# A perceiver block on one core: the gated layer as one stage with its last weight split early, and TensorE multiplying constants while it waits

**Trace summary.** The page is one execution under the profiler, slowest core; times in us unless marked ns, Lnnn a source line. Parts: engine busy times, 40 slices in busy tenths (PEclk is TensorE's granted clock), DMA queues, the critical chain, the costliest instruction groups (busy, mean ns, idle before and its releaser), DMA issues. The chain is left out here.

```text
span 1637.9 us, 24039 instructions
## 1 busy us (share of the span) xinstructions
PE 1536.0 (94%) x8272; PEld 896.8 (55%) x8272; DVE 1305.4 (80%) x3141; ACT 1157.9 (71%) x2188; POOL 259.6 (16%) x274
## 2 busy tenths in 40 slices
PE   7999999999999999999999999998967779889898
PEld 6666666666666644444444444444645455644776
DVE  4777777777777689999999999998878786597442
ACT  4666666666666599999999999994857356577431
POOL 6223322432243500000000000002000220410000
PEclk9999999999999999999999999999988769979899
DMA  7533334343433695655555555625200361542320
GB/s 213 173 130 128 141 117 136 122 148 111 143 115 132 195 204 123 179 122 129 125 127 128 129 129 128 146 65 190 103 18 10 90 157 48 133 114 66 96 92 26
DMA packets 111622, 199.84 MB, mean 122 GB/s; under 512 B 11881, under 2 KB 18057, under 8 KB 110990
## 3 DMA queue, kind: packets, MB, share of 16 engines
q1 hardware_dynamic: 111502, 198.32, 42.9%
HBM read 130.80 MB, written 54.71 MB: 113 GB/s over the span
## 5 line engine op out<-in xcount | busy, mean ns | idle before, releaser
L638 ACT ACTIVATE mix_probs<-l0x_bank 128x512 f32<-128x512 f32 x1024 | 508.6, 626 | 24.5 <-PE l0x_bank L709 24.5
L414 DVE CUSTOM_DVE_ANT_0 cm_above<-l0x_bank,cm_above 128x256 f32<-128x256 f32 x1024 | 372.8, 421 | 115.0 <-ACT cm_above L348 115.0
L670 DVE TENSOR_TENSOR mix_psums<-mix_psums,mix_probs 128x2048 f32<-128x2048 f32 x192 | 440.1, 2292 | 20.5 <-ACT mix_probs L638 0.9
L348 ACT ACTIVATE cm_above<-l0x_bank 128x512 f32<-128x512 f32 x512 | 279.4, 600 | 113.6 <-PE l0x_bank L459 113.5
L709 PE MATMUL l0x_bank<-l0x_qs,mix_ks 98*128 98x512 f32 x1024 | 280.0, 414 | 0.0
L709 PEld LDWEIGHTS l0x_bank<-l0x_qs,mix_ks 98*128 98x128 f32 x1024 | 182.3, 188 | 163.9 <-ACT mix_probs L638 82.6
L734 PE MATMUL l0x_bank<-mix_probs,mix_v 128*32 128x512 f32 x2048 | 245.3, 597 | 0.0
L41 PE MATMUL l0x_bank<-cm_wv,cm_ctx 128*128 128x512 f32 x816 | 223.9, 411 | 0.0
L41 PE MATMUL l0x_bank<-cm_ctx,cm_wk 128*128 128x512 f32 x816 | 223.7, 410 | 0.0
L41 PEld LDWEIGHTS l0x_bank<-cm_ctx,cm_wk 128*128 128x128 f32 x816 | 143.1, 188 | 56.4 <-issue 31.3
L41 PEld LDWEIGHTS l0x_bank<-cm_wv,cm_ctx 128*128 128x128 f32 x816 | 143.3, 188 | 55.9 <-issue 31.2
(11 more groups left out here) (370 smaller groups left out, 1728.5 us busy)
## 6 DMA issues: line engine op xcount, KB each, us to landing
mix_ks<-ctx_keys SPq DMA_DIRECT2D x192, 256.0 KB, 4.4
ctx_keys<-cm_k_cut SPq DMA_DIRECT2D x34, 1024.0 KB, 4.4
cm_ctx_raw<-ctxT SPq DMA_DIRECT2D x34, 512.0 KB, 6.7
ctx_values<-cm_v SPq DMA_DIRECT2D x17, 1024.0 KB, 5.2
mix_v<-ctx_values SPq DMA_DIRECT2D x64, 256.0 KB, 2.7
w_raw<-L_ffn_w SPq DMA_DIRECT2D x8, 1024.0 KB, 9.5
at_ks<-ctx_keys SPq DMA_DIRECT2D x12, 256.0 KB, 9.9
gu_raw<-L_ffn_w_gate SPq DMA_DIRECT2D x3, 1024.0 KB, 5.1
```

Source lines behind the costliest of these rows:

```text
L348: nc.scalar.activation(above[n % MX_SLOTS][:], bank[:, b:b + 2, HALF:], ACT.Relu).then_inc(max_cut, 1)
L414: nc.vector.tensor_tensor_reduce(out=rest, in0=bank[:, b + j, 0:HALF], in1=rest, scale=1.0, scalar=-FAR, op0=ALU.add, op1=ALU.max, accum_o ...
L638: nc.scalar.activation(probs[n % NPROBS][:, j, t, :], bank[:, i % RING, :], ACT.Exp, scale=SCALE).then_inc(ring_read, 1)
L670: nc.vector.tensor_tensor(total[:], total[:], p[:, :, t, :], ALU.add).then_inc(tile_added, 1)
```

**Starting point.**

- median of 3 runs: 1640.17 us
- the profiled execution: 1640.03 us
- its span, first to last instruction: 1637.9 us
- granted TensorE clock, mean: 0.96
- PE busy: 1536.0 us (94%)
- DVE busy: 1305.4 us (80%)
- ACT busy: 1157.9 us (71%)
- POOL busy: 259.6 us (16%)

**Task.**

```
x = x + L0_xattn(norm(x), ctx)     # 16 heads, 8192 context rows
x = x + L0_attn(norm(x))           # dynamic convolution
x = x + L0_ffn(norm(x))            # ternary weights, conv of 3, silu, quantised
x = x + L1_xattn(norm(x), ctx)     # causal: the first 512 context rows count
x = x + L1_attn(norm(x))           # self attention, ternary weights
x = x + L1_ffn(norm(x))            # gated, int32 weights / 127, hidden 1536
```

```
h = act_quant(n) @ weight_quant(w1).T      # 2048 columns
h = silu(conv3(h))
out = act_quant(h) @ weight_quant(w2).T
```

**Change tried.** A helper multiplies two constants, a tile of ones and the identity, `count` times into a piece of PSUM that nobody reads. It is called on TensorE's queue at 15 places in the code: at the start of the ternary layer (20, 8 and 3 times), after its transposes (6), after its first product (16, then 2), before and after the product with `wide` (4 and 6) and at the layer's end (10); in each attention layer and in the gated layer before the transposes (8, then 4 when the statistics are there) and behind them (6). Both operands are float32, so each multiplication stands as two records in a trace, as the product with `wide` does.

The gated layer becomes one stage. The down weight's high part and rest get room of their own (`high`; `low` lies over tiles that are done with by then), ACT copies it in three groups of four between the four gates of the last piece, DVE subtracts all twelve before the last piece's first `hid`. TensorE goes on with the down product right after the last up product: the first eight hidden tiles for all tokens, then the last four, token tile by token tile. The results go to the bank of the transposes, `ps_t`. The store of `x` is four transfers of 256 KB, each issued when its token tile is added.

```diff
+def stay_busy(pe, keep, out, count):
+    for _ in range(count):
+        pe.matmul(out, keep["ones"][:], keep["ident"][:], start=True, stop=True)
...
         @block.tensor          # ternary_ffn
         def _(pe):
+            spare, unread = ps_b[:, 3, 0:P], ps_a[:, 0, 0:P]
             after(pe, done)
+            stay_busy(nc.tensor, keep, spare, 20)
+            pe.wait_ge(normed_n, NORM_ALL)
+            stay_busy(nc.tensor, keep, spare, 8)
+            pe.wait_ge(q_steps, KT)
+            stay_busy(nc.tensor, keep, spare, 3)
             for t in range(KT):
...
                 ins.then_inc(turned, 1)
+            stay_busy(nc.tensor, keep, spare, 6)
...
                 ins.then_inc(h_full, 1)
+            stay_busy(nc.tensor, keep, unread, 16)
+            pe.wait_ge(most_n, HT // PAIR - 1)
+            stay_busy(nc.tensor, keep, unread, 2)
             pe.wait_ge(most_n, HT // PAIR)
...
             ins.then_inc(most_full, 1)
+            stay_busy(nc.tensor, keep, unread, 4)
             pe.wait_ge(wide_n, KT)
...
             ins.then_inc(col_full, 1)
+            stay_busy(nc.tensor, keep, unread, 6)
             pe.wait_ge(w2.cut_n, w2.PIECES)
...
+            stay_busy(nc.tensor, keep, unread, 10)
...
             def _(pe):         # attention_layer
+                spare = bank[:, KT - TURNED, 0:P]
                 after(pe, done)
+                stay_busy(nc.tensor, keep, spare, 8)
+                pe.wait_ge(normed_n, KT)
+                stay_busy(nc.tensor, keep, spare, 4)
...
                 turn()
+                stay_busy(nc.tensor, keep, spare, 6)
...
+                def down(part):          # gated_ffn, ACT
+                    act.wait_ge(down_in, 16)
+                    for k in range(KT * part, KT * part + KT):
+                        nc.scalar.copy(high[:, k, :], down_raw[:, k, :]).then_inc(down_hi_n, 1)
...
                         nc.scalar.activation(gate[:, m, :], ps_g[:, i % 2, :], ACT.Silu, scale=UNIT).then_inc(gate_n, 1)
+                        if c == PIECES - 1 and m < GT // KT:
+                            down(m)
...
                 for i in range(GT):      # gated_ffn, DVE
+                    if i == GT - KT:
+                        dve.wait_ge(turned, KT)
+                        dve.wait_ge(first_lo, KT)
+                        for k in range(GT):
+                            dve.wait_ge(down_hi_n, k + 1)
+                            nc.vector.tensor_tensor(low[k // KT][:, k % KT, :], down_raw[:, k, :], f32(high[:, k, :]),
+                                                    ALU.subtract).then_inc(down_lo_n, 1)
...
+                pe.wait_ge(down_lo_n, GT)    # gated_ffn, TensorE, behind the last up product
+                for k in range(GT - KT):
+                    pe.wait_ge(ht_lo, k + 1)
+                    for t in range(KT):
+                        outward(k, t)
+                pe.wait_ge(ht_lo, GT)
                 for t in range(KT):
+                    for k in range(GT - KT, GT):
+                        ins = outward(k, t)
+                    ins.then_inc(out_full, 1)
...
-                after(sp, done)              # build, SP
-                sp.dma_start(rows(out), keep["x"][:]).then_inc(stored, 16)
+                for t in range(KT):
+                    sp.wait_ge(added, t + 1)
+                    sp.dma_start(rows(out)[:, t, :], keep["x"][:, t, :]).then_inc(stored, 16)
```

More of the change, by code:

```diff
@@ L2203, in gated_ffn @@
             s = Scope(nc, stack, "gu", keep["stages"])
-            normed = s.sb("normed", [P, KT, D], F32)
+            with ExitStack() as under:
+                normed = Scope(nc, under, "gu", keep["stages"]).sb("normed", [P, KT, D], F32)
+            low = [s.sb("low0", [P, KT, D], F32R)]
             stats = s.sb("st", [P, KT, 6], F32), s.sb("mv", [P, KT, 2], F32), s.sb("root", [P, 3, KT], F32)
@@ L2209, in gated_ffn @@
             w_up = [s.sb(f"w1{i}", [P, KT, PIECE], F32R) for i in range(2)]
-            s.sb("under_probs", [P, UNDER_PROBS], F32)
-            raw = [s.sb(f"raw{i}", [P, KT, PIECE], mybir.dt.int32) for i in range(2)]
+            high = s.sb("high", [P, GT, D], F32R)
+            s.sb("under_probs", [P, UNDER_PROBS - GT * D], F32)
+            with ExitStack() as under:
+                raw = [Scope(nc, under, "gu", keep["stages"]).sb("raw0", [P, KT, PIECE], mybir.dt.int32)]
+            low.append(s.sb("low1", [P, KT, D], F32R))
+            raw.append(s.sb("raw1", [P, KT, PIECE], mybir.dt.int32))
             w = [[s.sb(f"w0{i}", [P, KT, PIECE], F32R) for i in range(2)], w_up]
-            first = s.sb("first", [P, KT, PIECE], F32)
+            with ExitStack() as under:
+                first = Scope(nc, under, "gu", keep["stages"]).sb("first", [P, KT, PIECE], F32)
+            low.append(s.sb("low2", [P, KT, D], F32R))
             ps_t = s.psum("ps_t", [P, KT, 512])
@@ L2217, in gated_ffn @@
             ps_u = s.psum("ps_u", [P, 2, 512])
+            ps_o = ps_t
+            down_hi_n, down_lo_n, out_full, added = s.sem("down_hi_n"), s.sem("down_lo_n"), s.sem("out_full"), s.sem("added")
             w_in, w_hi, w_lo, first_n, first_lo = s.sem("w_in"), s.sem("w_hi"), s.sem("w_lo"), s.sem("first_n"), s.sem("first_lo")
@@ L2319, in _ @@
                         weights(2 * (i // KT) + 3)
-                dve.wait_ge(ht_lo, GT)
+                for t in range(KT):
+                    dve.wait_ge(out_full, t + 1)
+                    nc.vector.scalar_tensor_tensor(out=x[:, t, :], in0=ps_o[:, t, :], scalar=UNIT, in1=x[:, t, :],
+                                                   op0=ALU.mult, op1=ALU.add).then_inc(added, 1)
+                dve.wait_ge(added, KT)
             @block.tensor
             def _(pe):
+                spare = ps_g[:, 1, 0:P]
                 after(pe, done)
+                stay_busy(nc.tensor, keep, spare, 8)
+                pe.wait_ge(normed_n, KT)
+                stay_busy(nc.tensor, keep, spare, 4)
                 for t in range(KT):
@@ new lines, in outward @@
+                def outward(k, t):
+                    tok = slice(P * t, P * t + P)
+                    return split_product(nc.tensor, ps_o[:, t, :], lambda _: ht[0][:, k, tok], lambda _: ht[1][:, k, tok],
+                                         lambda _: high[:, k, :], lambda _: low[k // KT][:, k % KT, :], steps=1,
+                                         start=(k == 0), stop=(k == GT - 1))
+                pe.wait_ge(down_lo_n, GT)
[3 more added lines that the diff above has]
+                        outward(k, t)
@@ L2388, in build @@
+                pe.wait_ge(ht_lo, GT)
+                for t in range(KT):
+                    for k in range(GT - KT, GT):
+                        ins = outward(k, t)
+                    ins.then_inc(out_full, 1)
+            keep["added"] = added
 def build(nc, I, out):
@@ L2432, in build @@
             gated_ffn(nc, I, keep)
-            done, stored = keep["done"], keep["stages"].sem("stored")
+            added, stored = keep["added"], keep["stages"].sem("stored")
             @block.sync
             def _(sp):
-                after(sp, done)
-                sp.dma_start(rows(out), keep["x"][:]).then_inc(stored, 16)
-                sp.wait_ge(stored, 16)
+                for t in range(KT):
+                    sp.wait_ge(added, t + 1)
+                    sp.dma_start(rows(out)[:, t, :], keep["x"][:, t, :]).then_inc(stored, 16)
+                sp.wait_ge(stored, 16 * KT)
 def layouts(a):
```

35 lines of the change are left out of this document (removed).

**Forecast.** It took TensorE's own time and the seams between its pieces in the gated layer as the bound; nine terms summed to 12.95 us off 1640.03, giving 1627.1, stated as 1627, with a range of 1619 to 1635.

**Outcome.** Run time went down by 0.88%.

Four runs of the changed kernel gave 1626.99 us in the median (1626.12 to 1630.41), four of the kernel before beside them 1642.57 (1635.78 to 1649.07). The ratio is 0.9912, with an interval of 0.9890 to 0.9934: 15.6 us less.

A forecast was written before the change was run, and what follows sets the result against it.

The forecast's parts named there:

- 1 ternary, first half: Ternary layer's first half: with TensorE at full clock, DVE's four subtractions end at 1225.7 instead of 1226.06; gain 0.4 us.
- 2 its middle: Ternary layer's middle: transposes start 0.1 to 0.2 us late, product with `wide` may speed up; gain 0.3, bounds -0.2 and +1.0.
- 3 second product: Ternary layer's second product at full clock, limited by `hq` coming in cuts: gain 1.2 us, bounds 0.8 and 1.4.
- 4 `xc`, to its last `q_lo`: Cross attention: TensorE wins 1.7 to 2.4 us, but POOL's memset holds `q_lo`; gain 0.5 us (0.3 to 2.0).
- 5 `sa`, to its last `q_lo`: Self attention: TensorE wins 1.0 us, but `q_lo` waits for POOL's split of the third weight; gain 0 (-0.2 to 1.0).
- 6 `gu`: to the gate, and the gate: Gated layer's start: subtractions end 1.05 us earlier, first gate falls from 13.18 to 10.93 us, 2.25 less; together 3.3.
- 7 seam: Between last up product and down product: the whole 3.75 us pause goes if the down weight is ready (3.4 to 3.8).
- 8 down product: Down product without the low clock: 8 records at 0.2 us each, gain 1.7 us.
- 9 store: After the last addition: only 256 KB remain to store, taking 2.5 us; gain 1.8 us, bounds 0.5 and 2.6.
- the late weight: Rival, gated layer's last piece: down weight lands late, stopping gates and up products; 1642 us for 19 us late; chance 0.03.

**Why the prediction was right, and where it wasn't.**

The forecast was 1627.0, the median is 1626.99; so close a hit is luck in part. Misses of both signs cancel, and the forecast took its gain of 12.95 us off one execution of the kernel before, 1640.03 us, which was a short one: that kernel's median was 1642.57 beside the changed kernel, and 1644.17 and 1644.05 beside the experiments. By the medians the gain is 15.6 us, by the two profiles 12.42, and no run shows where the other 3 us lie. The table compares the forecast with the profiles.

| term | forecast | measured |
|---|---|---|
| 1 ternary, first half | 0.4 | 0.51 |
| 2 its middle | 0.3 | -0.19 |
| 3 second product | 1.2 | 1.12 |
| 4 `xc`, to its last `q_lo` | 0.5 | 0.29 |
| 5 `sa`, to its last `q_lo` | 0 | 0.68 |
| 6 `gu`: to the gate, and the gate | 1.05 + 2.25 | 1.29 + 1.72 |
| 7 seam | 3.75 | 3.92 |
| 8 down product | 1.7 | 0.91 |
| 9 store | 1.8 | 2.30 |
| sum | 12.95 | 12.55 |

Two additions of the prediction are off without moving its range: the terms' low ends add up to 8.3, not 8.6, the high ends to 17.2, not 17.4; and eight records at 0.2 us are 1.6, not 1.7. The 0.2 us of terms 3 and 8 is a difference of two rows: at 0.50 a record took 5.8 / 14, 3.8 / 9 and 3.3 / 8, so 0.41 to 0.42 us, in the ternary product, the first gate and the down product, and at 1.00 one of an up piece 10.93 / 48 = 0.228.

Right were the two readings on which the sum rested. The fills held the clock in `gu` (1.00 through the first gate, its 48 records in 11.46 us), ended before each operand was ready, and brought the second ternary product to 1.00 from its first record, while `hq`, not TensorE, bounded what that is worth (term 3). And the seam went whole. ACT and DVE in the last piece, to be read beside the earlier trace rows:

```profile
1574.18 0.59 ACT L2325 ACTIVATE gu_gate<-gu_ps_g 128x512 f32<-128x512 f32 x1
1574.67 2.18 ACT L2303 CAST gu_high<-gf_down_raw 128x512 fp32r<-128x512 int32 x4
1576.74 0.59 ACT L2325 ACTIVATE gu_gate<-gu_ps_g 128x512 f32<-128x512 f32 x1
```

```profile
1572.84 7.53 DVE L2358 TENSOR_TENSOR gu_low<-gf_down_raw,gu_high 128x512 fp32r<-128x512 int32 x12
1582.24 0.69 DVE L2366 SCALAR_TENSOR_TENSOR gu_hid<-gu_ps_u,gu_gate 128x512 f32<-128x512 f32 x1 [1.87 <-issue]
```

From gate to gate, with four copies between, ACT takes 2.56 us (1574.18 to 1576.74), less than the 2.80 that TensorE takes for a tile of a gate piece (11.20 / 4; the forecast had 2.73), and DVE's twelve subtractions end 1.87 us before its next work. The down weight was issued at 1555.77 and landed after the 12.4 us of before: the late weight did not happen.

*Term 2* failed in this profile: "the product comes about 4 us after the first fill", so I took part of the gain. It came 4.4 us after, but the clock rose only at about 1274.84 (0.50 in the records before, 0.99 from there to 1275.20), 1.6 us behind the product's end. The loss of 0.1 to 0.2 that the step named is what is left. In the three profiles with 16 fills in which the product took 1.16 us the same term is a gain of 0.9 to 1.0. Both bounds occur, so 0.3 was a fair mean and no forecast of one run.

*Term 6*, mis-sized: the first gate was to fall "to the 10.93 of an up piece", but a gate takes 11.20 by itself, in the kernel before too:

```profile
1548.30 11.20 PE gu_ps_g L41 x48
```

The later gates' records follow each other every 0.233 us, the up products' every 0.227, and in the kernel with the moved tiles both every 0.227: I had read the up pieces alone. That is 0.27 of the 0.53 us missing. The rest is the first piece's own: its first record is followed after 0.34 us, and its span holds the tail of its last matmul, which the later pieces' spans don't.

*Term 8*, mis-sized by the same thing: eight slow records went, as forecast. But at the new places the 144 steps are longer, 0.232 instead of 0.227 us in the mean: 0.78 us by the kernel with the moved tiles. 1.7 - 0.8 = 0.9.

*Term 9*, mis-sized: 256 KB land in 2.0 us, not 2.5. The prediction calls the 2.7 us of the earlier trace rows the one row of that size, but the same trace has other transfers of 256 KB that take 3.5 to 9.9 us from issue to landing. It took the shortest, a load of another layer; by the others the split store would have won little or nothing. So the hit here is luck in part; the experiment with one store is what shows the gain.

*Term 4 and 5*, the attention layers: POOL's memset does set `q_lo` in `xc` (with the memset behind DVE's copies it came 2.28 us sooner). In `sa` it is, as said, POOL's split that `q_lo` waits for, and behind that the loads (the last line was 2.4 us before):

```profile
POOL sap_w L1686 <- ACT sap_w L1721: 16.4, 2, 10.1
DVE sa_q_lo L1772 <- POOL sap_w L1686: 7.6, 1, 7.6
ACT sap_w L1721 <- DMA sa_room<-L_attn_w_q: 4.7, 1, 4.7
```

The wait for POOL grew from 5.7 us to 7.6. Behind the last `q_lo` the forecast put nothing, and the layers moved: `xc` lost 1.42 us, `sa` won 1.39. Part of `xc`'s loss is the normaliser's small transfer, 3.51 us in the chain, for which the output projection waits (the chain of the kernel before doesn't pass through it):

```profile
1378.93 3.51 DMA xc_nm<-xc_inverses
```

Every kernel with fills shows 48.3 to 49.4 us from `xc`'s first probabilities to its end, the two without 47.0 and 47.1. The clock goes with it: past the first product of the scores it stays at 0.50 for another 10.1 us in the two without fills and for 11.0 to 13.0 in those with. That this is what makes `xc` longer fits, but no run took it apart. `sa` is 2.1 to 3.3 us shorter in every other column of the table, with fills and without (1.1 to 3.6 in all the profiles), so that isn't the fills' gain. Among the kernels with fills and the `sa` of the change, the low stretch in its second half lasts 17.1 to 27.3 us, and `sa` takes 117.9 to 119.0 us where it lasts 17.1 or 20.5, 119.4 to 120.4 where it lasts 23.9 or 27.3. Why the kernel before needs 121.43 with 17.1 isn't shown.

**What to carry to other kernels.**

In the kernel before, an idle TensorE cost twice, in the wait and in slow matmuls behind it: 5.22 us without a matmul ahead of `gu`'s transposes, and a first gate of 13.18 us. With products of constants on its queue the first gate took 11.46 or 11.47 us in every profile that had the gate's tiles at the same places, but in one of the two profiles without them, too. Size such a group to end before the operand comes: an overrun of 5.6 us was paid whole, and where the group left 4.85 us empty the clock fell all the same, and four transposes behind it took 1.06 us instead of 0.66. Count the gain only as far as the engine that is late next: here POOL, SP's queue of copies and the loads kept the attention layers from gaining what TensorE won, and `xc` even became longer, for a reason left open. And when a tile gets a new place, compare the step between matmuls before and after, not only their number: here it went from 0.227 to 0.232 us, 0.78 us over 144 of them.

**What the runs showed of the hardware that was not expected.**

The step of a 128 x 128 by 512 float32 matmul at a granted clock of 1.00 was not one number: 0.227 us in the mean for the up product and, before the change, the down product, 0.233 for the gate and 0.232 for the down product of the changed kernel (single steps 0.225 to 0.239). With the tiles moved by 416 and 608 bytes all three were at 0.227, worth 1.8 us. Transposes as fills held the clock in `gu` as the products of constants did, at 1.00 through 8.2 us with nothing else on TensorE. A DVE cast that takes 0.22 us ahead of a POOL memset took 3.93 with the memset begun before it. And without fills the clock at the first gate was 0.50 in one profile and 1.00 in another, behind the same instructions, so that one profile shows the loss and another doesn't.
